# The last stage of an eight-core transformer kernel: both biases added by TensorE, silu and product read straight from the banks, half of the rounding on ScalarE

## The chip, the cores and the metric

The kernel runs on all 8 cores of one Trainium2 chip. Each core computes the same 16 positions of every one of 16 sequences, 256 rows in all, and no core talks to another. A core has five engines that work in parallel and wait for each other through semaphores: TensorE (PE in the profile), VectorE (DVE), ScalarE (ACT), GpSimd (POOL) and SyncE (SP), which here only starts transfers. The metric is the device time of one execution in microseconds, as the slowest of the 8 cores has it.

## The reference, cut to what matters

Eight blocks follow each other, each adding a gated term to `x`: four cross-attention blocks and four feed-forward blocks. The change touches the last feed-forward block, and it places some preparation for it in the two blocks before. What that last block computes:

```python
def bit_linear(x, w, b):
    gamma_x = jnp.clip(jnp.max(jnp.abs(x), axis=-1, keepdims=True), 1e-05, None)
    scale_x = 127.0 / gamma_x
    x_dq = jnp.clip(jnp.round(x * scale_x), -128.0, 127.0) / scale_x
    gamma_w = jnp.clip(jnp.mean(jnp.abs(w)), 1e-05, None)
    w_dq = jnp.clip(jnp.round(w / gamma_w), -1.0, 1.0) * gamma_w
    return jnp.einsum('bsd,hd->bsh', x_dq, w_dq) + b
gate = jax.nn.silu(bit_linear(x, gate_w, gate_b))     # 256 -> 1024
val = bit_linear(x, val_w, val_b)                     # 256 -> 1024
return bit_linear(gate * val, out_w, out_b)           # 1024 -> 256
...
x = x + jnp.tanh(g_ffn[3]) * _L3_ffn_ref(_layernorm(x, axis=-1), ...)
```

So each row is rounded to integers by its own step size, multiplied with weights of -1, 0 and 1, scaled back, and a bias is added; the product of the two halves is rounded again by a step size that needs the largest entry of the whole row.

## The kernel before, in words

The program is a sequence of stages, one block of code each; at the end of a stage all engines meet. The stages that matter here are the last three. **The gated stage with `swi` names** (`gated_phase` with `routed` false, input by `SwigluInput`) multiplies in six tiles, three pairs: TensorE fills banks, ScalarE takes silu (L1212), VectorE multiplies (L1270), ScalarE splits off a high part `hid_h` (L1225), VectorE the low part `hid_l` (L1275), TensorE forms the down product (L1335), and VectorE scales it (L1281) and adds it to `x` (L154). **The causal stage** is an attention with 16 heads. **The last stage** is `bit_phase`. Its 256 rows are two tiles of 128 rows (`r` is 0 or 1), and the 1024 hidden columns are two halves of 512 (`i` is 0 or 1), so there are four pieces (r, i).

In the last stage before the change, VectorE normalises (L128), takes the peaks (L2071), the step sizes (L2074) and their inverses (L2075), rounds (L2077, L2081) and makes the scales (L2084). TensorE turns the rounded rows (L2220), ScalarE copies them out (`qxt`, L2175). Then TensorE fills, for each piece, a bank for the gate and one for the value, two matmuls each (L2229). VectorE makes `pre`, which is the gate's bank times scale plus bias (L2089); ScalarE scales the value's bank (L2181) and takes silu of `pre` (L2184); GpSimd adds the value's bias (L2205). VectorE multiplies three of the four pieces and GpSimd the fourth (both L2048), VectorE takes the peaks (L2098), the step size and its inverse (L2111), rounds in two steps (L2116, L2120); TensorE turns the result (L2238), ScalarE copies it (L2189), TensorE multiplies by the output weights (L2247) and VectorE adds to `x` (L2128), which SyncE stores.

What sets the order is the written program of each engine: an engine takes its instructions one after the other, and a wait holds all that stand behind it. `keep_busy(n)` (L163) puts 2n small matmuls of 128 columns into TensorE's program, whose results nobody reads. The last stage has two such blocks: `keep_busy(38)` ahead of the first transposes, and `keep_busy(46)` between the last bank and the transposes of tile 0. They stand in the program as any other work does.

## Time and profile before

| what | value |
|---|---|
| median of 3 runs | 265.89 us (264.63 to 282.42) |
| the profiled execution, own time | 266.82 us |
| its span on the slowest core (core 7) | 264.8 us |
| spans of the other cores | 261.1 to 264.7 us |
| mean granted clock | 0.983 on cores 0 and 5, 0.984 on core 7, 1.000 on the other five |
| busy share of that span | PE 83%, DVE 64%, ACT 51%, POOL 42% |
| `swi` stage, core 7 | about 188.5 to 209.5 us |
| causal stage, core 7 | about 209.5 to 238.5 us |
| last stage, core 7 | about 238.5 to the end |

The own time is what the run reports; the span is from the first to the last instruction that the profiler saw on one core, so 2.0 us of the own time lie outside it. Times in rows are microseconds from the span's start. The granted clock of TensorE is given as a share of 2.4 GHz: 1.00 is 2.4 GHz and 0.50 is 1.2 GHz.

### The profile page before, as it was taken

Reading aid. Unit: us, or ns where it says so; the run is one execution under the profiler, and the core shown is the slowest. Engines: PE = TensorE matmul, PEld = TensorE weight load, DVE = VectorE, ACT = ScalarE, POOL = GpSimd, SP = SyncE. Lnnn points to the kernel's source line nnn. Section 1 sums busy time; section 2 is a strip of 40 time slices with the busy share of each in tenths; the row PEclk is TensorE's granted clock in tenths of the full one; section 3 lists DMA queues with packets and bytes.
Section 4 is the critical chain, followed back from the end, with each engine's and each line's share of the span. In section 5 each row is a group of like instructions: output and inputs, shape, how many; then the busy total and the mean of one; then the engine's idle time right before and its main releaser. Section 6 shows DMA issues by size and latency. Waiting matters only on the chain. (4 is left out here: it accounts for less than half of the span.)

```text
span 264.8 us, 6634 instructions; the slowest of 8 cores (261.1 to 264.8 us)
## 1 busy us (share of the span) xinstructions
PE 220.7 (83%) x2663; PEld 191.0 (72%) x2663; DVE 169.3 (64%) x397; ACT 133.8 (51%) x279; POOL 112.5 (42%) x119
## 2 busy tenths in 40 slices
PE   0027999799989989999998988877799789997964
PEld 0025589787979979999988865545599768877742
DVE  0698578666635577555547868879525555666992
ACT  1393770387344476466424066678645246733711
POOL 1389141198510099788701099400100187004730
PEclk9999999999999999999999999999999999999985
DMA  5999999966330025730003800000000130000001
GB/s 101 300 352 338 314 326 339 340 196 214 119 123 0 2 65 179 225 128 2 0 2 86 318 0 4 2 0 2 0 2 0 44 138 4 2 2 2 2 0 40
DMA packets 9293, 28.57 MB, mean 108 GB/s; under 512 B 1390, under 2 KB 2542, under 8 KB 8240
## 3 DMA queue, kind: packets, MB, share of 16 engines
q1 hardware_dynamic: 9024, 27.33, 32.2%
q0 software_dynamic: 240, 0.83, 1.1%
q8 instruction: 21, 0.34, 0.5%
q14 instruction: 8, 0.07, 0.1%
HBM read 27.90 MB, written 0.26 MB: 106 GB/s over the span
## 5 line engine op out<-in xcount | busy, mean ns | idle before, releaser
L1234 POOL TENSOR_TENSOR experts_low<-ahead_moe_raw,experts_high 128x768 fp32r<-128x768 f32 x18 | 34.9, 1950 | 21.3 <-ACT experts_high L1202 21.3
L163 PE MATMUL wkv_ps_free<-all_ones_bf 128*128 128x128 bf16 x312 | 21.9, 234 | 13.6 <-POOL wkv_shift L448 13.6
L163 PEld LDWEIGHTS wkv_ps_free<-all_ones_bf 128*128 128x128 bf16 x312 | 20.1, 106 | 16.9 <-issue 16.8
L1506 DVE TENSOR_REDUCE ca_neg_max<-ca_ps_m 128x2 fp32r<-128x512 f32 x32 | 20.5, 685 | 3.4 <-PE ca_ps_m L1626 3.4
L1580 ACT ACTIVATE ca_prob<-ca_ps_s 128x512 f32<-128x512 f32 x32 | 16.5, 602 | 9.0 <-PE ca_ps_s L1647 8.3
L1275 DVE TENSOR_TENSOR moe_hid_l<-moe_hid,moe_hid_h 128x512 fp32r<-128x512 f32 x13 | 13.8, 1064 | 8.9 <-ACT moe_hid_h L1225 8.9
L1241 DVE TENSOR_TENSOR moe_silu<-moe_silu,moe_ps_u 128x512 f32<-128x512 f32 x13 | 8.9, 688 | 11.1 <-ACT moe_silu L1208 11.1
L874 POOL TENSOR_TENSOR experts_low<-ahead_moe_raw,experts_high 128x768 fp32r<-128x768 f32 x8 | 15.3, 1939 | 1.2 <-DVE ret_yn L832 1.0
L1335 PE MATMUL moe_ps_y<-experts_high,moe_hid_h 128*128 128x256 f32 x52 | 14.8, 285 | 0.6 <-DVE moe_hid_l L1275 0.6
L1314 PE MATMUL moe_ps_g<-experts_xh,experts_high 128*128 128x256 f32 x52 | 14.2, 294 | 1.3 <-POOL experts_low L1234 1.3
L1202 ACT CAST experts_high<-ahead_moe_raw 128x768 fp32r<-128x768 f32 x18 | 14.9, 830 | 0.4 <-PE moe_ps_y L1335 0.4
L1225 ACT CAST moe_hid_h<-moe_hid 128x512 fp32r<-128x512 f32 x13 | 8.1, 620 | 13.6 <-DVE moe_hid L1262 13.6
L1335 PE MATMUL moe_ps_y<-experts_low,moe_hid_h 128*128 128x256 f32 x52 | 14.7, 283 | 0.0
L1335 PE MATMUL moe_ps_y<-experts_high,moe_hid_l 128*128 128x256 f32 x52 | 14.7, 283 | 0.0
L1894 ACT ACTIVATE causal_prob<-causal_ps_s,causal_neg 128x128 f32<-128x128 f32 x32 | 11.3, 369 | 6.5 <-DVE causal_neg L1826 6.4
L1314 PE MATMUL moe_ps_g<-experts_xh,experts_low 128*128 128x256 f32 x52 | 13.6, 283 | 0.0
L1314 PE MATMUL moe_ps_u<-experts_xh,experts_high 128*128 128x256 f32 x52 | 13.6, 283 | 0.0
L1314 PE MATMUL moe_ps_u<-experts_xh,experts_low 128*128 128x256 f32 x52 | 13.6, 283 | 0.0
L1208 ACT ACTIVATE moe_silu<-moe_ps_g 128x512 f32<-128x512 f32 x13 | 7.8, 597 | 10.3 <-PE moe_ps_u L1314 10.3
L1647 PE MATMUL ca_ps_s<-ca_qs_max,all_kst 32*128 32x256 f32 x64 | 7.9, 324 | 5.4 <-ACT ca_prob L1580 5.4
L1314 PEld LDWEIGHTS moe_ps_g<-experts_xh,experts_high 128*128 128x128 f32 x52 | 9.9, 191 | 1.9 <-issue 1.0
L1801 POOL TENSOR_TENSOR causal_qbd<-causal_qt,all_causal_hmask 128x128 f32<-128x128 f32 x28 | 10.4, 409 | 2.1 <-ACT causal_qt L1878 2.1
(372 smaller groups left out, 674.7 us busy)
## 6 DMA issues: line engine op xcount, KB each, us to landing
ahead_moe_raw<-in_moe_w SPq DMA_DIRECT2D x13, 768.0 KB, 4.7
swi_w_swi_raw<-in_swi_w SPq DMA_DIRECT2D x1, 2304.0 KB, 9.8
wkv_xs<-in_x_all SPq DMA_DIRECT2D x4, 512.0 KB, 9.3
all_v<-in_ctx SPq DMA_DIRECT2D x2, 1024.0 KB, 13.9
all_vt<-in_ctx_t SPq DMA_DIRECT2D x1, 2048.0 KB, 24.9
all_bit_wq<-in_ca_k SPq DMA_DIRECT2D x1, 1024.0 KB, 17.8
ahead_ret_pack<-in_ret_pack SPq DMA_DIRECT2D x1, 1024.0 KB, 19.6
all_bit_raw<-in_bit_gate_w SPq DMA_DIRECT2D x1, 1024.0 KB, 23.6
```

What stands on the lines that cost most here:

```text
L163: nc.tensor.matmul(bank[:, 0:P], g.ones_bf[:], g.ones_bf[:], start=True, stop=True)
L874: nc.gpsimd.tensor_tensor(g.low[:, t % RING], g.moe_raw[:, t % RAW], g.high[:, t % RING], ALU.subtract).then_inc(w_low, 1)
L1202: nc.scalar.copy(g.high[:, t % ring], g.moe_raw[:, t % RAW]).then_inc(high_ready, 1)
L1234: nc.gpsimd.tensor_tensor(g.low[:, t % ring], g.moe_raw[:, t % RAW], g.high[:, t % ring], ALU.subtract).then_inc(low_ready, 1)
L1241: nc.vector.tensor_tensor(silu[:, p % 2], silu[:, p % 2], ps_u[p % 2][:], ALU.mult).then_inc(prod_ready, 1)
L1275: nc.vector.tensor_tensor(hid_l[:, p % 2], hid[:, p % 2], hid_h[:, p % 2], ALU.subtract).then_inc(hid_l_ready, 1)
L1314: ins = nc.tensor.matmul(dst[:, cols], wt[:, t % ring, at], xt[:, h], start=(m == 0), stop=(m == 3 * CH - 1))
L1335: ins = nc.tensor.matmul(ps_y[:, r], ht[:, p % 2, at], wt[:, t % ring, 2 * C:3 * C], start=(t == 0 and m == 0 and r == 0), stop=(t == tile ...
L1506: nc.vector.tensor_reduce(neg_max[:, u % 2, :, m, MAXROW:MAXROW + 1], ps_m[(NBLK * u + m) % 3][:], AX.X, ALU.max, negate=True).then_inc(ma ...
L1580: nc.scalar.activation(prob[:, u % 3, m], ps_s[e % 3][:], ACT.Exp).then_inc(s_taken, 1)
L1801: ins = eng.tensor_tensor(qbd[:, b, h], qt[:, h, b].rearrange("p (o t) -> p o t", o=1).to_broadcast([P, HH, TO]), hmask[:].rearrange("p (i ...
L1894: nc.scalar.activation(prob[:, n % 2, i], ps_s[n % 2][:, i], ACT.Exp, bias=neg[:, u:u + 1], accum_out=total[:, u:u + 1]).then_inc(prob_rea ...
```

## The change

Both biases of the last stage move into TensorE. A bank holds the sum of rounded inputs times rounded weights, and the true value is that sum times (weight size times row's step size), plus the bias. If the bias is divided by that factor first, it can be added in the bank, and one scale then does for both. The factor is a product of a number for each matrix (known early) and a number for each row (known late), so the added term is an outer product: a matmul of `inv_rows`, 64 x 256, with `bias_rows`, 64 x 1024. Both are split into a part that fits the reduced precision format and the rest, so that high and low rows stand in different rows of the 64.

- In the channel attention stage SyncE loads the biases (64 x 2050) and the output bias behind the loads that stand there; three loads at the start of the causal stage go.
- In the `swi` stage `bias_sides` (two ScalarE instructions of 64x1024) and `join_bias` (one VectorE instruction of 64x1024) make `bias_rows`, once for the gate ahead of the first pair, once for the value behind the last pair. The stage's last scaling waits for the second.
- At the causal stage's end GpSimd forms `gated_bias`, which it formed in the last stage before.
- In the last stage ScalarE builds two diagonal matrices of the inverse step sizes, TensorE multiplies them with ones (64x256, all rows equal), ScalarE copies that out and VectorE writes the low rows. Every bank gets a third matmul. ScalarE takes silu from the gate's bank with the scale, VectorE forms bank times scale times silu in one instruction for all four pieces, GpSimd has only the two sums of `base` left, and of each tile's first rounding step ScalarE does one half.

The core of the diff:

```diff
 class SwigluInput:
+    def bias_sides(self, act, n):
+        nc, g = self.nc, self.g
+        raw = g.bias_raw[:, n * HID:(n + 1) * HID]
+        act.wait_ge(g.bias_loaded, 16 * 2)
+        wait(act, self.bias_split, n)
+        nc.scalar.activation(self.bias_high[:], raw, ACT.Identity, scale=g.gw_inv[0:2 * ROW, n:n + 1]).then_inc(
+            self.bias_parts, 1)
+        act.wait_ge(self.low_scaled, 1)
+        nc.scalar.activation(self.bias_low[:], raw, ACT.Identity, scale=self.low_scale[:, n:n + 1]).then_inc(
+            self.bias_parts, 1)
+    def join_bias(self, dve, n):
+        nc, g = self.nc, self.g
+        dve.wait_ge(self.bias_parts, 2 * (n + 1))
+        nc.vector.scalar_tensor_tensor(g.bias_rows[:, n], self.bias_high[:], g.bias_raw[:, 2 * HID:2 * HID + 1],
+                                       self.bias_low[:], ALU.mult, ALU.add).then_inc(self.bias_split, 1)
...
+            if not routed:
+                source.join_bias(dve, 1)
             dve.wait_ge(down_made, tiles)
             ys = [ps_y[:, r] for r in range(NT)]
             if not routed:
+                dve.wait_ge(source.bias_split, 2)
...
             def product(r, i):
+                dve.wait_ge(val_made, 2 * r + i + 1)
                 dve.wait_ge(silu_ready, 2 * r + i + 1)
-                dve.wait_ge(val_ready, 2 * r + i + 1)
-                step.on(gate_times_value(nc.vector, r, i))
+                nc.vector.scalar_tensor_tensor(hid[:, r, half(i)], ps_v[i][:], scale[:, r, 1:2], act_g[:, r, half(i)],
+                                               ALU.mult, ALU.mult).then_inc(product_ready, 1)
...
+            def second_half_rounded(r):
+                act.wait_ge(inverse_ready, r + 1)
+                nc.scalar.activation(hid[:, r, half(1)], hid[:, r, half(1)], ACT.Identity, bias=plus_magic[:],
+                                     scale=inv_h[:, r:r + 1]).then_inc(rounded_by_act, 1)
...
+            pool.wait_ge(q_ready, NT)
+            for r in range(NT):
+                nc.gpsimd.tensor_tensor(base[:, r], g.x[:, r], g.gated_bias[:], ALU.add).then_inc(base_ready, 1)
...
             keep_busy(nc, g, ps_y[:, 0:C], 38)
+            pe.wait_ge(diag_ready, NT)
+            nc.tensor.matmul(ps_inv, g.ones[:, 0:2 * ROW], diag[:].rearrange("p r t -> p (r t)"), start=True,
+                             stop=True).then_inc(inv_made, 1)
...
-                            ins = nc.tensor.matmul(bank[:], qxt[:, r, h], w[:, h, half(i)], start=(h == 0),
-                                                   stop=(h == CH - 1))
+                            nc.tensor.matmul(bank[:], qxt[:, r, h], w[:, h, half(i)], start=(h == 0), stop=False)
+                        pe.wait_ge(inv_low, 1)
+                        ins = nc.tensor.matmul(bank[:], inv_rows[:, r * P:(r + 1) * P], g.bias_rows[:, n, half(i)],
+                                               start=False, stop=True)
                         ins.then_inc(made, 1)
             keep_busy(nc, g, ps_y[:, 0:C], 46)
```

TensorE in the last stage, after the change, from the first `keep_busy` block to the last bank of tile 0 and, behind the left-out rows, the second block and the transposes. `ps_g` and `ps_v` are the banks of gate and value, `ps_t` those of the second transposes.

```order
L163 MATMUL bit_ps_y<-all_ones_bf 128x128 x76
L2260 MATMUL bit_ps_y<-bit_diag,all_ones 64x256
L2266 MATMUL bit_ps_q<-all_ident_bf,bit_qx 128x128 x4
L2275 MATMUL bit_ps_g<-all_bit_wq,bit_qxt 128x512 x2
L2277 MATMUL bit_ps_g<-bias_bias_rows,bit_inv_rows 128x512
L2275 MATMUL bit_ps_v<-all_bit_wq,bit_qxt 128x512 x2
L2277 MATMUL bit_ps_v<-bias_bias_rows,bit_inv_rows 128x512
...
L163 MATMUL bit_ps_y<-all_ones_bf 128x128 x92
L2286 MATMUL bit_ps_t<-all_ident_bf,bit_qh 128x128 x8
L2295 MATMUL bit_ps_y<-all_bit_wq,bit_qht 128x256 x8
```

One matmul with ones stands ahead of the transposes, one more matmul in each of the eight banks, and the block of 92 stands where it stood, behind all of them and ahead of the transposes of tile 0.

VectorE at the end of the `swi` stage, before the change (the last pair, then the stage's result):

```order
L1270 SCALAR_TENSOR_TENSOR swi_hid<-swi_ps_u,swi_w_unit,swi_silu 128x256 x2
L1275 TENSOR_TENSOR swi_hid_l<-swi_hid,swi_hid_h 128x512
L1281 TENSOR_TENSOR swi_in_xn<-swi_ps_y,swi_w_down 128x256 x2
L154 SCALAR_TENSOR_TENSOR all_x<-swi_in_xn,all_gates,all_x 128x256 x2
L157 BN_STATS all_stats<-all_x 128x6 x2
```

The same place after the change:

```order
L1305 SCALAR_TENSOR_TENSOR swi_hid<-swi_ps_u,swi_w_unit,swi_silu 128x256 x2
L1310 TENSOR_TENSOR swi_hid_l<-swi_hid,swi_hid_h 128x512
L1152 SCALAR_TENSOR_TENSOR bias_bias_rows<-swi_in_bias_high,swi_w_bias_raw,swi_in_bias_low 64x1024
L1319 TENSOR_TENSOR swi_in_xn<-swi_ps_y,swi_w_down 128x256 x2
L154 SCALAR_TENSOR_TENSOR all_x<-swi_in_xn,all_gates,all_x 128x256 x2
```

The second join stands between the last low part and the scaling of the result. ScalarE makes its two inputs behind its last instruction of the stage as it was before:

```order
L1258 CAST swi_hid_h<-swi_hid 128x512
L1137 ACTIVATE swi_in_bias_high<-swi_w_bias_raw,all_gw_inv 64x1024
L1140 ACTIVATE swi_in_bias_low<-swi_w_bias_raw,swi_in_low_scale 64x1024
L1217 UNCONDITIONAL_BRANCH
L1911 UNCONDITIONAL_BRANCH
```

Before, the branch that ends the stage stood right behind the cast.

## Rows read from the trace of the kernel before

**Rows 1.** View of the cores: span and mean granted TensorE clock.

```profile
core 1: 262.4 us, clock 1.000
...
core 7: 264.8 us, clock 0.984
```

**Rows 2.** Chain of waits, core 7, the end: start, length, what.

```profile
258.45 0.62 PE bit_ps_t L2238 x4
...
259.73 1.90 PE bit_ps_y L2247 x8
...
261.66 0.48 DVE all_x L2128
```

**Rows 3.** Timeline, core 7, `swi` stage: start, length, instruction, [idle before <-releaser].

```profile
196.03 1.28 ACT L1212 ACT_TABLE_LOAD   x1 [3.18 <-PE swi_ps_u L1314]
...
197.84 0.88 DVE L1270 SCALAR_TENSOR_TENSOR swi_hid<-swi_ps_u,swi_w_unit,swi_silu 128x256 f32<-128x256 f32 x2 [4.47 <-ACT swi_silu L1212]
...
203.46 0.62 ACT L1225 CAST swi_hid_h<-swi_hid 128x512 fp32r<-128x512 f32 x1 [0.68 <-DVE swi_hid L1270]
205.21 0.28 PE L1335 MATMUL swi_ps_y<-swi_w_swi_high,swi_hid_l 128*128 128x256 f32 x1
205.32 0.28 PE L1335 MATMUL swi_ps_y<-swi_w_swi_high,swi_hid_h 128*128 128x256 f32 x1
...
206.60 0.76 DVE L1281 TENSOR_TENSOR swi_in_xn<-swi_ps_y,swi_w_down 128x256 f32<-128x256 f32 x2 [1.79 <-PE swi_ps_y L1335]
...
209.50 2.28 PE L163 MATMUL causal_ps_f<-all_ones_bf 128*128 128x128 bf16 x38 [1.36 <-PEq L1184]
```

**Rows 4.** Groups by line, core 7: duration min/median/max in ns, first and last start, sizes.

```profile
L180 ACT ACTIVATE all_bit_wq<-all_bit_raw,all_minus_magic x6: 1134/1150/1169, 181.6 to 190.7; 128x1024 bf16<-128x1024 f32 x6
...
L1270 DVE SCALAR_TENSOR_TENSOR swi_hid<-swi_ps_u,swi_w_unit,swi_silu x6: 474/477/485, 197.8 to 203.0; 128x256 f32<-128x256 f32 x6
...
L2089 DVE SCALAR_TENSOR_TENSOR bit_pre<-bit_ps_g,bit_scale,bias_bias x4: 750/751/751, 245.2 to 247.7; 128x512 f32<-128x512 f32 x4
```

**Rows 5.** Timeline, core 7, last stage up to the first bank.

```profile
238.59 4.40 PE L163 MATMUL bit_ps_y<-all_ones_bf 128*128 128x128 bf16 x76 [0.69 <-PEq L1790]
...
241.71 0.69 DVE L2074 TENSOR_SCALAR bit_size<-bit_peak 128x2 f32<-128x2 f32 x1
...
243.84 0.37 ACT L2175 COPY bit_qxt<-bit_ps_q 128x256 bf16<-128x256 bf16 x1 [3.79 <-PE bit_ps_q L2220]
...
244.46 0.59 PE L2229 MATMUL bit_ps_g<-all_bit_wq,bit_qxt 128*128 128x512 bf16 x2
```

**Rows 6.** Timeline, core 7, a group of float32 matmuls at the causal stage's end.

```profile
235.88 1.13 PE L1957 MATMUL causal_ps_f<-all_ident,causal_weighted 128*128 128x128 f32 x8
```

**Rows 7.** Timeline, core 7, last stage from the banks to the first transposes.

```profile
245.20 3.24 DVE L2089 SCALAR_TENSOR_TENSOR bit_pre<-bit_ps_g,bit_scale,bias_bias 128x512 f32<-128x512 f32 x4 [1.27 <-PE bit_ps_g L2229]
...
247.91 5.30 PE L163 MATMUL bit_ps_y<-all_ones_bf 128*128 128x128 bf16 x92
...
255.04 0.73 PE L2238 MATMUL bit_ps_t<-all_ident_bf,bit_qh 128*128 128x128 bf16 x8 [1.83 <-DVE bit_qh L2120]
```

**Rows 8.** Groups by line, core 7, last stage: duration min/median/max in ns.

```profile
L2181 ACT ACTIVATE bit_val<-bit_ps_v,bit_scale x4: 679/688/697, 245.6 to 248.9; 128x512 f32<-128x512 f32 x4
...
L2098 DVE TENSOR_REDUCE bit_peaks_h<-bit_hid x4: 672/674/686, 249.5 to 256.0; 128x1 f32<-128x512 f32 x4
L2116 DVE TENSOR_SCALAR bit_hid<-bit_hid,bit_inv_h x4: 474/483/1295, 253.0 to 257.6; 128x512 f32<-128x512 f32 x4
...
L2103 DVE TENSOR_SCALAR bit_half_size<-bit_peaks_h x2: 139/146/153, 251.1 to 256.6; 128x1 f32<-128x1 f32 x2
```

**Rows 9.** Timeline of core 1, the end of its last stage.

```profile
256.97 0.73 PE L2238 MATMUL bit_ps_t<-all_ident_bf,bit_qh 128*128 128x128 bf16 x8 [1.24 <-DVE bit_qh L2120]
...
259.18 0.48 DVE L2128 SCALAR_TENSOR_TENSOR all_x<-bit_ps_y,bit_scale_h,bit_base 128x256 f32<-128x256 f32 x1 [1.23 <-PE bit_ps_y L2247]
```

**Rows 10.** Windows, core 7: stretch and length, busy time of each engine, clock, DMA.

```profile
256.40:262.00 5.60, 4.47 (x24) 2.56 (x22) 3.23 (x11) 1.23 (x3) 0.00 (x0) 0.50 0.07 23
```

More of the change, by code:

```diff
@@ L1790, in causal_attention_phase @@
     with nc.Block(no_gpsimd_drain=True) as block:
-        @block.sync
-        def _(sp):
-            for n, name in enumerate(("bit_gate_b", "bit_val_b")):
-                sp.dma_start(g.bias[n][:], a[name]).then_inc(g.bias_loaded, 16)
-            sp.dma_start(g.out_bias[:], a["bit_out_b"]).then_inc(g.bias_loaded, 16)
         def block_queries(eng, n, ready):
@@ L2133, in _ @@
             dve.wait_ge(scale_ready, NT)
-            dve.wait_ge(g.bias_loaded, 16 * 3)
-            for r in range(NT):
-                for i in range(2):
-                    gate(r, i)
+            low_rows()
             product(0, 0)
-            after(step.n)
             half_peak(0, 0)
@@ L2151, in _ @@
             inverse(0)
-            after(step.n)
+            half_peak(1, 0)
             rounded(0)
-            half_peak(1, 0)
-            dve.wait_ge(last_hid_ready, 1)
-            half_peak(1, 1)
+            product(1, 1)
             after(step.n - 1)
             guarded(1)
+            half_peak(1, 1)
             after(step.n)
@@ L2162, in _ @@
             inverse(1)
-            after(step.n)
             rounded(1)
@@ L2341, in program @@
             with ExitStack() as last:
+                ph = Phase(nc, last, "bias")
+                g.bias_rows = ph.sb("bias_rows", [2 * ROW, 2, HID], F32R)
+                g.gated_bias = ph.sb("gated_bias", [P, C])
+                g.bias_gated = ph.sem("bias_gated")
                 with ExitStack() as inner:
@@ L2347, in program @@
                     gated_phase(nc, inner, a, g, "swi", SWI_TILES, 6, False)
-                ph = Phase(nc, last, "bias")
-                g.bias = [ph.sb(f"bias{n}", [P, HID]) for n in range(2)]
-                g.out_bias = ph.sb("out_bias", [P, C])
-                g.bias_loaded = ph.sem("bias_loaded")
                 with ExitStack() as inner:
@@ L2423, in lay_out @@
     a["bit_out_w"] = contraction(np.asarray(w["L3_ffn_out_w"]).T).reshape(P, -1)
-    a["bit_gate_b"] = rows(w["L3_ffn_gate_b"])
-    a["bit_val_b"] = rows(w["L3_ffn_val_b"])
+    bias_rows = np.zeros((2 * ROW, 2 * HID + 2), np.float32)
+    for block in (0, ROW):
+        bias_rows[block:block + 2, 0:HID] = np.asarray(w["L3_ffn_gate_b"])
+        bias_rows[block:block + 2, HID:2 * HID] = np.asarray(w["L3_ffn_val_b"])
+        bias_rows[block:block + 2, 2 * HID:] = [[1.0, 0.0], [-1.0, 1.0]]
+    a["bit_bias"] = bias_rows
     a["bit_out_b"] = rows(w["L3_ffn_out_b"])
```

107 lines of the change are left out of this document (66 added, 41 removed).

## The prediction

> **What bounds the kernel now.** I read the view of the cores first. Core 7 is the slowest, with a mean granted clock of 0.984; cores 0 and 5 were below 1.000 in the same way, and the other five kept the full clock, as core 1 did [rows 1]. Then the chain of waits. It lies in the last stage, and its end is a ladder: VectorE's rounding of tile 1, transposes at 258.45, a ScalarE copy, output matmuls at 259.73, VectorE's last sum at 261.66 [rows 2]. On core 7 the clock is 0.50 from 256.4 on [rows 10], and its eight output matmuls take 1.90 us [rows 2]. From the start of tile 1's transposes to the start of the last sum core 7 needs 261.66 - 258.45 = 3.21 us, core 1 259.18 - 256.97 = 2.21 [rows 9]. What TensorE did before the clock fell: it ended its block of 92 at 253.2 and was idle for 1.83 us until the rounding of tile 0 was ready at 255.04 [rows 7]. So before the change VectorE is late and TensorE waits. I then read the timeline for everything that the change displaces, in order of time.
>
> **Part 1: the `swi` stage, first half of the bias rows.** Two ScalarE instructions of 1024 columns at 1.15 us each [rows 4] come in ahead of silu, and one VectorE instruction behind the low parts. ScalarE stood idle there for 3.18 us and VectorE for 4.47, both waiting for the first pair's banks [rows 3], so 2.3 us of the one and 2.3 + 1.3 of the other fit. Hidden: 0. If that cover were gone they would cost up to 3.6 us.
>
> **Part 2: the `swi` stage, second half.** ScalarE starts the last `hid_h` at 203.46 and is free at 204.08 [rows 3]. Two instructions of 1024 columns follow at 1.15, about 0.1 of each overlapping: 206.2. VectorE, which has nothing left but the result, now waits for them, and then joins. A three-operand instruction of this kind takes 0.477 us at 256 columns and 0.751 at 512 [rows 4], 0.53 us for each 512 more, so 1.29 at 1024. (Bounds: 0.75, if 64 partitions or the format made it no dearer than 512 columns, and 1.50, twice the row.) It ends at 207.5, and behind it on VectorE is queued the scaling of the result, which began at 206.60 [rows 3]. Who waits for that is all of the rest: the sum, the statistics, the end of the stage. **+0.95 us**, bounds +0.4 and +1.15. TensorE's own filling block of 28 began at 206.41 and lasts 1.74 as before, so its gap ahead of the causal stage grows from 1.36 [rows 3] to about 2.3 us.
>
> **Part 3: the causal stage.** Its loads go to a stage where the queue behind them is empty; the loads at 209.5 had no reader near. GpSimd's one instruction more comes when GpSimd has ended its list. 0.
>
> **Part 4: the last stage up to the banks.** The sums of `base` leave the time of the step sizes. The instruction on 128 x 2 numbers that took 0.69 us [rows 5] beside them should take 0.15, as one on 128 x 1 does [rows 8], so the inverses are ready at least 0.5 us sooner. But TensorE can't use it. Its block of 76 began at 238.59 and is issued until about 242.8 [rows 5], and only then comes the new matmul with ones, float32, 256 columns. Four float32 matmuls of 128 columns are eight records in 1.13 us, a spacing of 0.12 [rows 6], so one of 256 columns is about 4 x 0.12 = 0.46 us: 243.26. The result reaches ScalarE some 0.25 later; its copy (256 columns) and then that of the turned rows take 0.37 each with a little overlap [rows 5]: 243.5, 243.85, 244.2. (The diagonals that it multiplies, two ScalarE instructions of 128 columns behind the inverses at about 242.0, are done by 242.8.) Before, that second copy ended at 243.84 + 0.37 = 244.21 [rows 5]. **0**, bounds -0.1 (a cheaper matmul) and +0.5 (the inverses no sooner than before). The gain of the inputs is spent.
>
> **Part 5: the banks.** A bank was two bf16 matmuls of 512 columns, 0.43 us. Now a matmul in the rounded format with 64 rows and 512 columns is added. That format's spacing at 256 columns is 205.32 - 205.21 = 0.11 to 0.12 [rows 3], so 0.22 to 0.24 at 512; I take 0.22. (Bounds: 0.11, if 64 rows halved it, and 0.92, if it ran as the float32 rows do, eight times 0.115.) First bank: started at 244.46 before, seen by VectorE at 245.20 [rows 5, 7], so 245.42 now; each further one 0.65 later; the eighth is issued at 244.46 + 8 x 0.65 = 249.66. The Trainium skill, TensorE: Matmul & The Clock Gate, the table Why this matters for your kernels, says that a single matmul of few rows lasts as long as one with 128, the gain being only in running several side by side. By it the lower bound would fall, and the eight would cost 1.8 us and not 0.9; no row of this case has a lone matmul of 64 rows.
>
> **Part 6: VectorE's chain.** First product at about 246.1 (the value's bank at 246.07, silu from the bank with a scale 0.69 [rows 8] after 245.42). Then four products at 0.75 (as the instruction that reads a bank and two operands [rows 4]), four peaks at 0.67, six roundings at up to 0.48 [rows 8] and eight small ones at 0.15 [rows 8]: 3.0 + 2.7 + 2.9 + 1.2 = 9.8, less the last rounding of tile 1, which only the second half needs, and some overlaps: tile 1's first half is ready near 254.8. Before it was 258.4. ScalarE's halves of the rounding (0.69) end before VectorE's own half and its second step. So the chain that was the bound gains 3.6 us, and it is tempting to book that. Tile 0 is ready at about 251.3.
>
> **Part 7: what is late next.** The block of 92 stands in TensorE's program between the eighth bank and tile 0's transposes. It took 5.30 us from 247.91 [rows 7], of which 0.2 is the last matmul's tail. It now starts at 249.66 and is issued until 249.66 + 5.1 = 254.75. Tile 0's transposes wait for it for 3.4 us with their input ready. From the transposes to the last sum's start core 1 needs 2.21 us at full clock [rows 9], and TensorE's part of that is 0.2 less, the way from the last matmul to VectorE; so tile 1's transposes start at 256.75, its input by then 2 us old. The last sum starts 2.21 later [rows 9]: 258.95. Against core 7's 261.66 that is **-2.7 us**, if the clock stays up, of which 1.0 is the clock and 1.7 the rest. It should stay: TensorE goes straight from the block into real work, without the idle 1.83 us of before. If it fell there, up to 0.9 of it would go.
>
> **Sum.** +0.95 + 0 - 2.7 = -1.8 us on the core that ended last. Its span goes from 264.8 to 263.0, the own time from 266.82 to 265.0. The median of the runs shown is 0.93 lower than the profiled execution; I take the same difference off it: 265.89 - 1.8 = **264.1 us**. A core whose clock did not fall gains only 1.7 - 0.95 = 0.8, but such cores were 2.4 us and more ahead [rows 1].
>
> **The rivals.**
> *A, the chain's gain comes through.* If the block of 92 didn't hold the transposes, the last sum would start at 254.8 + 2.21 = 257.0, -4.6 on core 7, and with +0.95 the run would be 262.2. For it speaks that VectorE is the engine in the chain; against it, the order of TensorE's program.
> *B, the clock falls at the start of the causal stage.* This is the one that ends on the other side. TensorE's gap there grows to 2.3 us, more than the 1.83 after which three of eight cores lost their clock within about 3 us, and the slowest of eight decides. The first block of 38 took 2.28 us [rows 3]; at 0.50 it would take twice that, and the causal stage's queries wait behind it: up to +2.3 us, with its first transposes some +2.4. Then -1.8 + 2.4 = +0.6: **266.5**, slower than before. It decides from about 1.8 us of loss on, which needs the fall in the first half of that block. Against it: right behind the gap TensorE has dense work, where in the last stage only sixteen short matmuls came within 2 us. The Trainium skill, same page, What's actually happening, calls the throttled clock the default that activity releases; by it alone any longer gap is a risk, and this row pair (1.36 us without a fall, 1.83 with one on three cores) agrees with that.
> *C, the third matmul costs the float32 price.* 0.92 for 0.22 in eight banks is +5.6 us on TensorE, whose program is now the bound: 269.7. The Trainium skill, FP8 and Floating Point Precision, TensorE Precision Notes, tells of four passes for true float32 and of a truncated read for the reduced format. The operands here have the format of the 0.12 us rows, so the row speaks against C.
> *D, part 2 hides.* If the join cost nothing: -2.7, 263.2.
>
> **How the numbers follow.** Forecast as summed, 0.55 (263.4 to 264.8 with the bounds of parts 2 and 4, or 265.2 if the clock falls at the very end). A 0.05, 262.2. B 0.24, 265.0 to 266.5. C 0.05, 269.7. D 0.06, 263.2. The rest 0.05: disturbances between stages. The range 262.4 to 266.8 leaves A and C out and keeps 8 in 10 and a little more. A change of 2% is 5.3 us, which is about what a measurement of this kernel can tell from no change: faster by more than that would need more than all that VectorE saves (0.03), slower by more needs C with B (0.04), within it 0.93.
>
> **What would show it.** Right: in the `swi` stage VectorE's scaling starts near 207.5, behind a join of 1.3 us, and TensorE's gap ahead of the causal stage is about 2.3 us; the third matmul of a bank spaced at 0.22; GpSimd without work in the last stage but for two sums; TensorE's block of 92 starting some 5.2 us after the first bank's start (before: 3.4), and no idle time of TensorE ahead of tile 0's transposes, whose releaser is the queue and not VectorE; mean clock 1.000 on all cores; in the chain of waits the block of TensorE in place of VectorE's roundings. Wrong: a clock below 1.00 in the causal stage (B), transposes that wait for VectorE (then part 6 is too short), spacing of 0.9 (C), or a first bank later than 0.5 us against the stage's start (part 4).

## The result, and the profile after

The changed kernel takes **268.14 us** (median of 5 runs, 267.19 to 268.46), the kernel before 265.58 beside it (5 runs): a ratio of 1.0086, 95% interval 1.0060 to 1.0112. It is slower by 2.6 us between these medians (2.3 by the ratio), and 4.0 us over the forecast of 264.1, outside the range. Whatever the kernel, in some executions two or more cores run at a lower clock for long stretches and the time is some per cent longer; the ratios and intervals leave those out, the medians don't, and three of e3's four executions were of that kind. In the profiled execution (own time 268.26) core 5 ended last. All eight cores lost their full clock somewhere, where three had before [rows 1]. The view of the cores, span and mean granted clock:

```profile
core 1: 265.0 us, clock 0.991
...
core 5: 266.2 us, clock 0.992
...
core 7: 265.0 us, clock 0.990
```

To see where the time went I take each stage from its first statistics instruction on VectorE (L107) to the next stage's, and the last one to the start of the last sum (`all_x`). All times are us; a range is over the eight cores.

| | `swi` | causal | last |
|---|---|---|---|
| before | 19.85 to 19.88 | 29.08 to 29.13 | 22.08 (five cores), 23.07 to 23.08 (cores 0, 5, 7: clock fell) |
| forecast for core 7 | 20.81 | 29.09 | 20.4 |
| changed | 20.45 to 20.53 | 30.28 to 30.72 | 23.36 |

On core 5 against core 7 of before that is +0.60, +1.19 and +0.29. Core 5 began the `swi` stage 0.64 earlier, so its span is 1.4 us longer, as is its own time (268.26 against 266.82). The medians are further apart mainly because the profiled execution of before was itself 1.2 us above its median.

**The chain of waits, its end**, core 5 (answers to [rows 2]):

```profile
253.42 5.24 PE bit_ps_y L163 x92
258.67 0.24 PE bit_ps_t L2286 x4
...
258.93 1.07 ACT bit_qht L2243 x2
260.00 0.72 ACT bit_hid L2234
...
260.75 0.06 DVE bit_qh L2167
...
262.02 1.05 PE bit_ps_y L2295 x8
...
263.09 0.48 DVE all_x L2175
```

The block of 92 stands in it, as forecast, but it begins at 253.4 instead of near 250; and behind it is an instruction that the forecast had called done in time, ScalarE's rounding (L2234).

**The `swi` stage's end and the gap**, timeline of core 5 (answers to [rows 3]):

```profile
205.17 1.28 DVE L1152 SCALAR_TENSOR_TENSOR bias_bias_rows<-swi_in_bias_high,swi_w_bias_raw,swi_in_bias_low 64x1024 fp32r<-64x1024 f32 x1 [1.40 <-ACT swi_in_bias_low L1140]
206.56 0.76 DVE L1319 TENSOR_TENSOR swi_in_xn<-swi_ps_y,swi_w_down 128x256 f32<-128x256 f32 x2
...
209.45 3.05 PE L163 MATMUL causal_ps_f<-all_ones_bf 128*128 128x128 bf16 x38 [2.36 <-PEq L1217]
```

The join takes 1.28 us with the scaling right behind it, and TensorE's gap is 2.36. The block of 38 then takes 3.05 us where it took 2.28. The windows of TensorE there show why (stretch and length, busy time, clock, DMA):

```profile
210.00:211.00 1.00, 1.00 (x20) 0.88 0.00 0
211.00:214.00 3.00, 3.00 (x27) 0.50 0.01 3
214.00:216.00 2.00, 2.00 (x20) 0.96 0.00 0
```

On core 5 the clock drops to 0.50 some 1.3 us after work has begun again (0.88 is the mean of the window from 210 to 211) and is back some three us later. That is the latest fall of the eight cores; core 6 has the earliest, within 0.1 us of the block's start. Its block and its windows:

```profile
208.18 3.91 PE L163 MATMUL causal_ps_f<-all_ones_bf 128*128 128x128 bf16 x38 [2.37 <-PEq L1217]
```

```profile
208.30:211.60 3.30, 3.30 (x33) 0.50 0.01 2
211.60:213.00 1.40, 1.40 (x24) 0.97 0.00 0
```

It is at 0.50 for about 3.4 us too, and its causal stage takes 30.71 us where core 5's takes 30.28: the earlier the fall, the more of the low stretch lies on the dense work.

**The banks**, timeline of TensorE, core 5 (answers to [rows 5, 7]):

```profile
245.63 0.59 PE L2275 MATMUL bit_ps_g<-all_bit_wq,bit_qxt 128*128 128x512 bf16 x2
246.16 0.50 PE L2277 MATMUL bit_ps_g<-bias_bias_rows,bit_inv_rows 64*128 64x512 f32 x1
246.59 0.60 PE L2275 MATMUL bit_ps_v<-all_bit_wq,bit_qxt 128*128 128x512 bf16 x2
...
253.36 5.31 PE L163 MATMUL bit_ps_y<-all_ones_bf 128*128 128x128 bf16 x92
258.50 0.61 PE L2286 MATMUL bit_ps_t<-all_ident_bf,bit_qh 128*128 128x128 bf16 x8
```

A bank takes 246.59 - 245.63 = 0.96 us, against 0.43 before and 0.65 in the forecast. The bank's own pair needs 0.53 until the third matmul begins and the third 0.43 more. The eighth bank is issued at 253.36, 7.73 us after the first began; the forecast said 5.2.

**Tile 1**, timelines of ScalarE and VectorE, core 5 (answers to [rows 9]):

```profile
258.93 1.07 ACT L2243 COPY bit_qht<-bit_ps_t 128x512 bf16<-128x512 bf16 x2 [5.04 <-PE bit_ps_t L2286]
259.89 0.83 ACT L2234 ACTIVATE bit_hid<-bit_hid,bit_plus_magic,bit_inv_h 128x512 f32<-128x512 f32 x1
```

```profile
260.75 0.43 DVE L2167 TENSOR_SCALAR bit_qh<-bit_hid 128x512 bf16<-128x512 f32 x1 [3.46 <-ACT bit_hid L2234]
```

(The second half of tile 1 is the one that waits; VectorE has ended its first half at 257.29, in time.) ScalarE's rounding of tile 1 stands in its program behind tile 0's two copies. These wait for TensorE, which is in its block of 92, so VectorE waits 3.46 us for a rounding whose input had long been there.

### The profile page after: what moved, and what is told of

Its sections match the earlier page's. It is cut to its first block and busy times, and to the rows that moved or that the text cites. A ratio compares the mean times of both kernels' runs of the same rounds, so it can differ in the third digit from the quotient of the medians.

```text
span 266.2 us, 6657 instructions; the slowest of 8 cores (264.8 to 266.2 us)
## 1 busy us (share of the span) xinstructions
PE 223.6 (84%) x2673; PEld 192.1 (72%) x2673; DVE 168.0 (63%) x396; ACT 138.8 (52%) x284; POOL 105.2 (40%) x115
```

## The experiments

The four causes to test: the block of 92 that holds the transposes; the 64-row matmuls; the longer gap ahead of the causal stage with the clock; ScalarE's order. Stage lengths below are as in the table above. Each time stands beside runs of the kernel before on the same chip.

### One edit each

**e1_fill**, more filling in the gap:

```diff
-            keep_busy(nc, g, ps_g[0], 14)
+            keep_busy(nc, g, ps_g[0], 14 if routed else 22)
```

> The changed kernel with 16 more filling matmuls at the end of the swi stage (28 become 44, about 0.9 us), so that TensorE's gap ahead of the causal stage is about 1.4 us again and not 2.36; nothing else waits for them. Theory 1, the longer gap costs the clock: the granted clock stays 1.00 in the causal stage on every core, the first block of 38 takes 2.28 us again, the causal stage is 29.1 us long and not 30.3 to 30.7, and the run takes 1.2 to 1.6 us less than the changed kernel, about 266.7 us, ratio to the kernel before near 1.004. Theory 2, the causal stage grew for another reason (GpSimd's additional instruction, the moved loads, other addresses): its length stays at 30.3 or more and the time near 268.1 us.

Measured: 266.77 us, ratio 1.0064 (1.0039 to 1.0089). Gap 1.46, causal stage 29.08 to 29.10 on all cores, clock 1.00 there; `swi` and last stage as in the changed kernel. TensorE on core 5:

```profile
203.68 2.63 PE L163 MATMUL swi_ps_g<-all_ones_bf 128*128 128x128 bf16 x44
207.78 2.28 PE L163 MATMUL causal_ps_f<-all_ones_bf 128*128 128x128 bf16 x38 [1.46 <-PEq L1217]
```

The whole loss of the causal stage is the clock, and it goes with the length of TensorE's idle time: nothing else was changed here.

**e2_k128**, the bias matmul on 128 rows:

```diff
-    inv_rows = ph.sb("inv_rows", [2 * ROW, NT * P], F32R)
+    inv_rows = ph.sb("inv_rows", [P, NT * P], F32R)
```

and `bias_raw`, `bias_rows` and their sides likewise, with zeros in the rest.

> The changed kernel with bias_rows and inv_rows on 128 rows in place of 64; rows 64 to 127 of bias_rows are zero, so the sums are the same. Theory 1, it is the 64 rows that make the third matmul of a bank take 0.43 us and the bf16 ones behind it 0.11 more: with 128 rows it is spaced at about 0.22, a bank takes about 0.65 us and not 0.97, TensorE's block of 92 starts 5.3 us after the first bank and not 7.7, and the run takes 2.5 us less, 265.6 us. Theory 2, the format or the width does it: spacing stays at 0.43 and the time at 268.1 us or a little over, for the wider copies.

Measured: 265.76 us, ratio 1.0012 (0.9993 to 1.0032). TensorE, core 4:

```profile
246.23 0.60 PE L2275 MATMUL bit_ps_v<-all_bit_wq,bit_qxt 128*128 128x512 bf16 x2
246.48 0.58 PE L2277 MATMUL bit_ps_v<-bias_bias_rows,bit_inv_rows 128*128 128x512 f32 x1
246.91 0.60 PE L2275 MATMUL bit_ps_g<-all_bit_wq,bit_qxt 128*128 128x512 bf16 x2
```

A bank takes 0.68, and the last stage 20.99 on every core (-2.37). Twice the rows, half of them zero, and less time: the forecast's 0.65 was right for a matmul of this format, and wrong for one of 64 rows.

**e3_halves**, each bank in two column halves of 256 with a bias matmul each:

```diff
+                        for c in range(2):
+                            cols = slice(c * HALF // 2, (c + 1) * HALF // 2)
...
+                            ins = nc.tensor.matmul(bank[:, cols], inv_rows[:, r * P:(r + 1) * P],
+                                                   g.bias_rows[:, n, of], start=False, stop=True)
```

> The changed kernel with each bank filled in two groups of 256 columns (two bf16 matmuls and the bias matmul each, still 64 rows). Theory 1, 64 rows: the bias matmul of 256 columns is spaced at about 0.22 us, twice the 0.12 of the rows of the swi stage, a bank takes at least as long as before, 0.97 us, the time stays at 268.1 us or rises by up to 1. Theory 2, width (only at 512 columns the format runs at half rate): 0.12 us each, a bank takes about 0.7 us, and the time falls by about 2 us.

Measured: a bank takes 1.27 us. TensorE, core 0:

```profile
245.83 0.39 PE L2278 MATMUL bit_ps_v<-all_bit_wq,bit_qxt 128*128 128x256 bf16 x2
246.15 0.38 PE L2280 MATMUL bit_ps_v<-bias_bias_rows,bit_inv_rows 64*128 64x256 f32 x1
246.47 0.39 PE L2278 MATMUL bit_ps_v<-all_bit_wq,bit_qxt 128*128 128x256 bf16 x2
```

A 64-row matmul of 256 columns is spaced at 0.31 to 0.32. The last stage takes 25.80 us on the five cores that kept their clock in it, 2.44 more than in the changed kernel. The median of the times, 276.85 us (4 runs), is no measure of the edit; the lowest was 271.39, 3.3 over the changed kernel, where at most 1 more was expected. Halving the columns of the 64-row matmul didn't halve its spacing, and two of them for each bank doubled the extra.

**e4_kb4**, the block of 92 cut to 8:

```diff
-            keep_busy(nc, g, ps_y[:, 0:C], 46)
+            keep_busy(nc, g, ps_y[:, 0:C], 4)
```

> The changed kernel with 8 matmuls in place of 92 in the block between the last bank and the first transposes of tile 0. Theory 1, that block is what holds the end: transposes of tile 0 start when their input is ready, about 0.5 us after the last bank in place of 5.1, those of tile 1 about 3.9 after the last bank in place of 7.1, and the run takes 3.0 to 3.6 us less than the changed kernel, about 264.8 us, provided the clock stays up. Theory 2, with the filling gone the clock falls in the last stage: TensorE's matmuls of the end take twice as long, and only 2 us or less are left of the gain. Theory 3, what the prediction called -4.6 if nothing held the transposes.

Measured: 265.68 us, ratio 1.0014 (0.9994 to 1.0035). TensorE, core 4:

```profile
252.34 0.62 PE L163 MATMUL bit_ps_y<-all_ones_bf 128*128 128x128 bf16 x8
252.90 0.89 PE L2286 MATMUL bit_ps_t<-all_ident_bf,bit_qh 128*128 128x128 bf16 x8
...
256.33 0.73 PE L2286 MATMUL bit_ps_t<-all_ident_bf,bit_qh 128*128 128x128 bf16 x8 [1.26 <-DVE bit_qh L2167]
```

The last stage is 19.80 to 19.83 on seven cores, 3.5 less; tile 1 waits for VectorE again, and ScalarE's rounding is in time. On one core the clock fell near the end (20.55). The time is 2.5 us less than the changed kernel's and not 3.0 to 3.6: the expectation was right for the stage and missed the total, of which the slowest core decides.

**e5_later**, the value's join moved into the causal stage:

```diff
-            if not routed:
-                source.join_bias(dve, 1)
             dve.wait_ge(down_made, tiles)
...
-                dve.wait_ge(source.bias_split, 2)
...
                 norm.apply(nc, q[:, r], g.x, r).then_inc(q_ready, 1)
+            join_sides(nc, g, dve, 1)
             dve.wait_ge(qt_ready, 1)
```

> The changed kernel with one edit: the join of the value's bias rows leaves the end of the swi stage and stands on VectorE in the causal stage, behind the normalised queries, where VectorE waits for 1.2 us anyway; the scaling of the swi result no longer waits for it. Theory (the 1.28 us join makes TensorE's gap ahead of the causal stage 2.36 us long, and the clock falls in the causal stage because of that gap): swi stage about 19.5 us (changed kernel 20.5), TensorE's gap back to 1.4 us, clock 1.00 at the start of the causal stage on all cores, causal stage 29.1 to 29.2, last stage 23.35: about 2.3 us less than the changed kernel in its fallen state, so 265.7. Rival (the fall has another cause, such as the added loads or GpSimd's one instruction more, and the kernel with more filling only hid it): swi 19.5, but the causal stage stays at 30.3 and more on most cores, and the time at 267.1.

Measured: 265.76 us, ratio 1.0007 (0.9980 to 1.0035). `swi` 19.44 to 19.53, causal 29.14 to 29.19 on all cores, last 23.35. Core 2, VectorE and TensorE:

```profile
209.59 1.27 DVE L1103 SCALAR_TENSOR_TENSOR bias_bias_rows<-bias_high,swi_w_bias_raw,bias_low 64x1024 fp32r<-64x1024 f32 x1
```

```profile
207.53 2.28 PE L163 MATMUL causal_ps_f<-all_ones_bf 128*128 128x128 bf16 x38 [1.36 <-PEq L1218]
```

In its new place the join costs 0.06 us. In its old one it cost 1.00 in the `swi` stage, and in the profiled execution 1.1 to 1.6 more in the next through the clock.

**e6_order**, ScalarE's two roundings ahead of all copies:

```diff
             for r in range(NT):
                 second_half_rounded(r)
+            for r in range(NT):
                 for i in range(2):
                     act.wait_ge(ht_made, 2 * r + i + 1)
```

> The changed kernel with one edit: ScalarE rounds the second half of tile 1 before it takes tile 0's transposed blocks out of their banks. Theory (tile 1's sum is 0.4 us late because ScalarE's rounding of tile 1 is queued behind two copies that wait for TensorE's block of 92): ScalarE's rounding of tile 1 begins near 255 to 256, no wait of VectorE on it, last stage 22.9 to 23.0 us instead of 23.36, total 0.4 us less. Rival (the way from the last transposes through ScalarE's copies to the output matmuls is what takes 2.6 us, and the rounding is beside it): last stage 23.36.

Measured: 267.82 us, ratio 1.0078 (1.0052 to 1.0105). The last stage takes 22.94 to 22.98, 0.40 less; ScalarE's rounding, core 3:

```profile
255.15 0.81 ACT L2234 ACTIVATE bit_hid<-bit_hid,bit_plus_magic,bit_inv_h 128x512 f32<-128x512 f32 x1 [2.45 <-DVE bit_inv_h L2157]
```

**e7_bf16**, the bias operands in bf16, on 64 rows (the bias is less exact):

```diff
-    inv_rows = ph.sb("inv_rows", [2 * ROW, NT * P], F32R)
+    inv_rows = ph.sb("inv_rows", [2 * ROW, NT * P], BF16)
```

> The changed kernel with the bias rows, their two sides and the turned inverses in bf16 instead of the reduced float32 format, still 64 rows and 512 columns; the bias keeps only about 16 bits. It separates the rows from the format, since 128 rows in the reduced format took 0.26 us and 64 rows 0.43 with 0.11 more for the next pair. Theory R (64 rows cost, in any format): a bank stays near 0.97 us and the last stage at 23.3. Theory F (only the reduced format with 64 rows costs): a bank takes 3 x 0.215 = 0.65 us, as forecast at first, and the last stage 21.0, since the block of 92 starts 2.5 us sooner.

Measured (one execution): neither theory. TensorE, core 7:

```profile
246.36 0.60 PE L2275 MATMUL bit_ps_v<-all_bit_wq,bit_qxt 128*128 128x512 bf16 x2
246.90 0.39 PE L2277 MATMUL bit_ps_v<-bias_bias_rows,bit_inv_rows 64*128 64x512 bf16 x1
247.22 0.61 PE L2275 MATMUL bit_ps_g<-all_bit_wq,bit_qxt 128*128 128x512 bf16 x2
```

A bank takes 0.86, the last stage 22.48. The 64 rows cost in either format, and more in the reduced float32 one.

**e12_twice**, both pairs first, then both 64-row matmuls:

```diff
+                    banks = ((ps_g[i], gate_w, gate_made, silu_ready), (ps_v[i], val_w, val_made, product_ready))
...
+                    pe.wait_ge(inv_low, 1)
+                    for n, (bank, w, made, read) in enumerate(banks):
```

> The changed kernel with the order of matmuls changed in the last stage: gate pair, value pair, then the gate's and the value's bias matmul one behind the other, both with the same 64 rows of inverses. It separates a price of each change between 128 and 64 rows from a price of every 64-row matmul. Theory S (the change of rows costs about 0.2 us on the way in and 0.11 on the way out, whatever the columns, as the halves suggested): two banks take 4 x 0.215 + 2 x 0.215 + 0.2 + 0.11 = 1.6 us instead of 1.94, the block of 92 starts 1.3 us sooner, last stage 22.0 to 22.2. Theory M (every 64-row matmul of this format takes 0.43): two banks 0.86 + 0.86 + 0.11 = 1.83, last stage 22.9.

Measured (one execution), TensorE, core 1:

```profile
245.42 0.59 PE L2275 MATMUL bit_ps_g<-all_bit_wq,bit_qxt 128*128 128x512 bf16 x2
245.85 0.59 PE L2275 MATMUL bit_ps_v<-all_bit_wq,bit_qxt 128*128 128x512 bf16 x2
246.38 0.50 PE L2278 MATMUL bit_ps_g<-bias_bias_rows,bit_inv_rows 64*128 64x512 f32 x1
246.71 0.39 PE L2278 MATMUL bit_ps_v<-bias_bias_rows,bit_inv_rows 64*128 64x512 f32 x1
247.04 0.60 PE L2275 MATMUL bit_ps_g<-all_bit_wq,bit_qxt 128*128 128x512 bf16 x2
```

Two banks take 1.62 us instead of 1.93, the last stage 22.14. That is theory S. Six matmuls of 512 columns at 0.215 are 1.29, so 0.33 is left, for one visit to the 64-row matmuls.

What stands beyond 0.215 for each matmul of 512 columns, by visits:

| | visits | extra | for each visit |
|---|---|---|---|
| changed kernel, one bank | 1 | 0.96 - 0.645 | 0.32 |
| e12, two banks | 1 | 1.62 - 1.29 | 0.33 |
| e3, one bank | 2 | 1.27 - 0.645 | 0.31 |
| e7 (bf16), one bank | 1 | 0.86 - 0.645 | 0.21 |
| e2 (128 rows), one bank | 1 | 0.68 - 0.645 | 0.04 |

The price belongs to the change between 128 and 64 rows; neither the columns (256 or 512) nor the number of 64-row matmuls (one or two) moves it, and the format moves it only from 0.32 to 0.21.

Rows of the weight loads (PEld) show where a part of it lies. The load for the third matmul of a bank, in the changed kernel on core 5 (64 rows) and in e2 on core 4 (128 rows):

```profile
246.16 0.18 PEld L2277 LDWEIGHTS bit_ps_g<-bias_bias_rows,bit_inv_rows 64*128 64x128 f32 x1 [0.42 <-issue]
```

```profile
246.45 0.19 PEld L2277 LDWEIGHTS bit_ps_v<-bias_bias_rows,bit_inv_rows 128*128 128x128 f32 x1
```

In e2 the pair's second matmul begins at 246.23 + 0.215 = 246.45, and the load runs beside it. In the changed kernel the second matmul begins at 245.63 + 0.215 = 245.85 and the load only at 246.16, 0.31 later, when that matmul's 0.215 are over: it is no longer covered, and `issue` says that it waited for nothing that the profile shows. In bf16 such a load takes 0.09 instead of 0.18 (e7, 246.90 on core 7), and the visit costs 0.11 less. This is a reading of the rows; no edit tested it, and why TensorE begins the load so late these runs don't show.

### The clock and the early gain, on the kernel before

**e11_gap**, only the gap made longer:

```diff
-            keep_busy(nc, g, ps_g[0], 14)
+            keep_busy(nc, g, ps_g[0], 14 if routed else 5)
```

> The kernel before with one edit: TensorE's block of 28 at the end of the swi stage cut to 10, so that its gap ahead of the causal stage grows from 1.36 us to about 2.36, as in the changed kernel, with nothing else touched. Theory (the gap alone lets the clock fall): causal stage 30.2 to 30.8 us on most or all cores instead of 29.09, clock 0.50 within two us of its start, total 1.2 to 1.7 us more than before. Rival (the gap needs company: added DMAs, GpSimd's instruction or the wider gap's place in time): causal stage 29.09, time as before.

Measured: 266.80 us, ratio 1.0037 (1.0017 to 1.0057), which is 1.0 us and a little less than was expected. Gap 2.36. Cores 1 to 4 have a causal stage of 30.54 to 30.72; the other four kept 29.08 to 29.11. The block of 38 on core 2:

```profile
207.29 3.31 PE L163 MATMUL causal_ps_f<-all_ones_bf 128*128 128x128 bf16 x38 [2.36 <-PEq L1184]
```

So the gap needs no company. Whether a core falls with it isn't certain: four of eight here, all eight in the changed kernel's profile, and by their mean clocks four to eight in its five timed executions. What decides between cores with the same gap was not tried.

**e8_table**, the wait of ScalarE for its late roundings moved ahead of its copies:

```diff
             round_half(nc, g, i).then_inc(self.late_rounded, 1)
+        act.wait_ge(self.late_rounded, 2)
...
-        act.wait_ge(self.late_rounded, 2)
```

> The kernel before with one edit: in the swi stage ScalarE's wait for its own two late roundings of weights stands right behind them and no longer behind the copies of the turned input, so that nothing but the wait for the first pair of banks stands between the copies and silu. Theory (the swi stage lost only 0.60 us where the join's delay alone is 0.95, because the table load of silu, 1.28 us, no longer begins after the wait for the banks but before it): the table load begins before 193 instead of 196.03, the first silu 1.2 us sooner, the swi stage 19.4 to 19.6 us instead of 19.86, total about 0.35 us less. Rival (the table load stays behind the wait, and the changed kernel's early load comes from the added ScalarE instructions): swi stage 19.86, time unchanged.

Measured: 265.79 us, ratio 0.9999 (0.9973 to 1.0026): the total doesn't tell. The stage does: 19.71 to 19.74 instead of 19.86, less of a gain than the 19.4 to 19.6 expected. ScalarE, core 2:

```profile
190.43 1.28 ACT L1212 ACT_TABLE_LOAD   x1
193.55 0.84 ACT L1212 ACTIVATE swi_silu<-swi_ps_g,swi_w_unit 128x256 f32<-128x256 f32 x2 [1.83 <-PE swi_ps_u L1314]
```

The load, at 196.03 behind 3.18 us of waiting before [rows 3], is now in that idle time, but only 0.14 of its 1.28 us comes through, since TensorE runs almost without a gap in this stage and bounds it.

**e15_place**, the same and unused tiles where the changed kernel has its bias tiles:

```diff
+                    ph = Phase(nc, inner, "spare")
+                    ph.sb("bias_raw", [64, 2050])
...
```

> The kernel before with ScalarE's wait moved as in the experiment on the table load, and with unused tiles of the sizes of the new bias tiles placed where the changed kernel has them, so that the swi stage's own tiles lie at the changed kernel's places in memory. The swi stage of the changed kernel's matmuls of 256 columns are spaced 0.117 us, those of the kernel before 0.120. If the place of the tiles sets it: six of them take 0.70 us here instead of 0.72, swi stage 19.45 instead of 19.72. If not: 0.72 and 19.72 as before.

Measured (one execution): 19.49 to 19.52, 0.21 less than without the tiles; TensorE's matmuls there are spaced 0.117 to 0.118 us, 0.120 without them. The changed kernel without the join (e5) has 19.45. So 0.35 of the 0.41 us is told: 0.14 by the load, 0.21 by the tiles' places.

### The repairs together

**e9_best**: 128 rows, the join in the causal stage, the block of 92 cut to 16, and e6's order.

> The changed kernel with four repairs, one for each cause found: the value's join moved into the causal stage, the bias matmuls on 128 rows (64 of them zero), the block of 92 ahead of tile 0's transposes cut to 16, and ScalarE's rounding of tile 1 ahead of its copies of tile 0. If the causes add: swi stage 19.45, causal stage 29.15 with the clock at 1.00 where it begins, last stage 18.2 to 18.4 where the clock holds and up to 1.0 more where it falls at the very end; 4.1 to 4.5 us less than the kernel before, 261.0 to 261.5. Rival (with the block cut the clock falls earlier in the last stage, since TensorE idles about 0.7 us ahead of tile 0 and 1.3 us ahead of tile 1): last stage 19.4 on most cores, 262.3.

Measured: 263.57 us, ratio 0.9930 (0.9906 to 0.9954), and a miss: last stage 20.43 to 20.84. TensorE, core 4:

```profile
249.61 0.73 PE L2287 MATMUL bit_ps_t<-all_ident_bf,bit_qh 128*128 128x128 bf16 x8 [0.57 <-DVE bit_qh L2167]
253.22 1.89 PE L2296 MATMUL bit_ps_y<-all_bit_wq,bit_qht 128*128 128x256 bf16 x8 [2.87 <-ACT bit_qht L2244]
```

With the block gone, the copies of tile 0 are the urgent work, and e6's order puts them behind a rounding that can't begin for two more us. TensorE idles 2.87, and around the end of that the clock falls to 0.50: the output matmuls take 1.89 us instead of 1.10.

**e10_fill**: the same with a block of 12 between tile 0's outputs and tile 1's transposes.

> The same kernel with a further block of 12 matmuls without a reader between tile 0's output matmuls and tile 1's transposes, 0.7 us of TensorE's 1.3 idle there. If the clock falls at the very end without it, this keeps it: last stage 18.3 on all cores, 261.0. If the clock holds anyway, no difference. Against it: the block is late when tile 1 is ready early, up to +0.3.

Measured: 265.06 us, ratio 0.9981 (0.9964 to 0.9999), last stage 21.50 to 21.72, another miss: the filling comes behind a gap of 2.87 to 2.88. The clock falls during tile 0's output matmuls or in the block itself, which takes 1.49 us on six cores and 1.18 on two where 0.7 was meant.

**e13_sum**: e9 without e6's order.

> Three repairs and ScalarE's order left alone: the value's join in the causal stage, the bias matmuls on 128 rows, the block of 92 cut to 16. The kernel with all four lost 2.87 us between tile 0's transposes and its output matmuls, while ScalarE's copies stood behind the rounding of tile 1. If that order was the loss: swi stage 19.45, causal stage 29.15, tile 0's copies follow its transposes within 0.5 us, TensorE's transposes of tile 1 some 3.3 us behind those of tile 0, last stage 18.2 to 18.4 where the clock holds and up to 1.0 more where it falls at the end; time 261.0 to 261.8. If the chain is bound elsewhere: last stage 19.5 and more, 262.3.

Measured: **261.41 us**, ratio 0.9856 (0.9830 to 0.9881). `swi` 19.44 to 19.52, causal 29.14 to 29.16, last 18.38 on all eight cores. TensorE, core 3:

```profile
250.17 0.73 PE L2286 MATMUL bit_ps_t<-all_ident_bf,bit_qh 128*128 128x128 bf16 x8 [0.57 <-DVE bit_qh L2167]
251.24 1.10 PE L2295 MATMUL bit_ps_y<-all_bit_wq,bit_qht 128*128 128x256 bf16 x8 [0.34 <-ACT bit_qht L2243]
253.44 0.73 PE L2286 MATMUL bit_ps_t<-all_ident_bf,bit_qh 128*128 128x128 bf16 x8 [1.10 <-DVE bit_qh L2167]
```

**e14_sum_fill**: the same with blocks of 24 ahead of tile 0 and of 24 ahead of tile 1.

> The same with TensorE's idle time in the last stage filled by matmuls without a reader: the block ahead of tile 0 has 24 instead of 16, and 24 more stand between tile 0's output matmuls and tile 1's transposes. If idle TensorE lets the clock fall at the end of the kernel without them, this one keeps 1.00 to the end and its last stage is 18.3 to 18.5 on all cores, with the time at 261.0; if the clock holds in both, this one is no faster, and slower by up to 0.3 where the blocks end late.

Measured: 261.01 us, ratio 0.9833 (0.9805 to 0.9860), last stage 18.44 to 18.46. Against e13 the intervals overlap: e13 kept the clock through the last stage anyway.

## Why the prediction was wrong, point by point

Two terms of the sum failed: the 0.22 for the third matmul of a bank (part 5), which measured 0.53 and made TensorE's path 2.5 us longer, and the 0 for the causal stage (part 3), which the clock made 1.19 us on core 5. A smaller one is ScalarE's rounding, put down as done in time (part 6, 0.38 us).

- **Part 1 (hidden)** was right. The early sides and the join lie in the wait for the first banks.
- **Part 2 (+0.95)** was right in mechanism and size: the join lasts 1.28 us (forecast 1.29; the two rows give 0.55 and not 0.53 for each 512 columns, so 1.30), and e5 prices it at 1.00. The stage lost only 0.60, because 0.41 came back that the forecast had at nothing: silu's table load moved ahead of the wait for the banks, and the tiles' places shortened the matmuls.
- **Part 3 (causal stage 0)** was wrong, +1.19 on core 5. Its own argument, on loads and GpSimd, held. It was rival B, given 0.24, that happened: part 2's gap let the clock fall, on all cores of the profiled execution. The price, up to 2.4 with a fall in the first half of the block of 38, was too high though the fall did come there on six of the eight cores: it assumed 0.50 for the whole block, while the clock was back after about 3.4 us, so that even core 6, with a fall at the very start, lost 1.6. Against B I had set the dense work behind the gap; this profile and e11 show that it doesn't protect. The Trainium skill, TensorE: Matmul & The Clock Gate, What's actually happening, has the throttled clock as the default that activity releases; the windows above agree with that, with the fall coming up to 1.3 us after the idle time has ended.
- **Part 4 (0)** was right: the first bank starts 5.9 us after the stage began, as before.
- **Part 5 (0.22 for each third matmul)** is the term that failed most. A visit to 64 rows between matmuls of 128 costs 0.32 over that. Eight of them are the +2.53 by which the block of 92 came late. The part's own bounds, 0.11 and 0.92, held the measured 0.53, but the spread of the main forecast took up the bounds of parts 2 and 4 alone, rival C was priced only at the far end, with a chance of 0.05, and rows of 128-row matmuls stood for a 64-row one. The Trainium skill, same page, Why this matters for your kernels, says that a single matmul of few rows lasts as long as one with 128, and I cited it; the measurement disagrees here: between neighbours of 128 rows it takes longer.
- **Part 6** was right that VectorE gains and that this is not to be booked. The gain was 2.3 us and not 3.6: tile 1's first half was ready 11.7 us after the first bank's start (14.0 before), since the products now waited for the slower banks. With faster banks and the short block, in e13, the last stage is 22.08 - 18.38 = 3.7 shorter than where the clock held before. Its sentence that ScalarE's halves of the rounding end before VectorE's was wrong for tile 1: +0.38, and 0.40 by e6. I had asked when its input was ready and not what stands ahead of it on ScalarE.
- **Part 7 (-2.7)** was right in mechanism: the block holds tile 0's transposes (e4: 3.5 us of the last stage go without it), and no idle time is left ahead of them. With part 5's delay ahead of it, -2.7 became +0.29. The first transposes of the two tiles are 2.00 us apart, as forecast; it is the second half of tile 1's that comes late. The clock stayed at 1.00 in this stage.

The sum: forecast -1.8; part 2's side gain -0.35, the causal stage +1.19, the banks +2.53, ScalarE's order +0.38, and 0.1 of rest in the last stage give +2.0, which is what the stages of core 5 show against core 7. e13 closes the account from the other side: with the 64 rows, the join's place and the long block out of the way (the order is no loss once the block is short) the kernel is 4.1 us faster than before instead of 2.6 slower. A part of that belongs to the shorter block, which the kernel before has long too. It was not run with a short one; there TensorE is idle for 1.83 us behind the block, so I would expect no gain, but that is argued, not shown.

One more statement was off: that 2% is about what a measurement can tell from no change. The interval of the result is 0.26% to each side, so a loss of 0.9% is well told from none.

## What to carry to other kernels

When an engine in order is given new work, look up what waits ahead of that work on the same engine, and ask again after every other edit: e6's order gained 0.40 us behind a long block and lost over two without it. A delay upstream of TensorE can count twice where it lengthens a gap, once for itself and once for the clock; the move of one instruction into a later stage's idle time repaired both. And price a matmul of another shape by a row of that shape in the same company, or widen the forecast until it holds both ends.

## What the hardware showed that I had not expected

- A change between 128 and 64 rows and back on TensorE cost 0.31 to 0.33 us for each visit in the reduced float32 format and 0.21 in bf16, whatever the columns (256 or 512) and with one or two 64-row matmuls in the visit. The load of the 64 rows' weights (0.18 us, 0.09 in bf16) no longer ran beside the matmul before it. Padding to 128 rows with zeros left 0.04.
- TensorE's clock fell to 0.50 behind a gap of 2.36 us on four to eight of eight cores, and behind 1.36 or 1.46 on none at this place. In the changed kernel's profile it fell 0.1 to 1.3 us into the dense work behind the gap and was back after about 3.4 us.
- The same matmuls of 256 columns in the `swi` stage were spaced 0.120 or 0.117 us, by where other tiles had pushed theirs in memory: 0.21 us in a stage of 19.7 (e8 against e15). Which tile's place does it was not tried.
